# Six ternary tiles a group instead of eight: the last 24 are made during the output projection

## The chip, the cores and the metric

The kernel runs as one program on the 8 cores of one Trainium2 chip, each on its own 2048 of the 16384 token rows. The metric is the device time of the slowest core in microseconds. TensorE (PE in the rows) multiplies, VectorE (DVE), ScalarE (ACT) and GpSimd (POOL) do the rest, and SyncE (SP) issues most of the DMAs. Each engine runs its own program strictly in order, and the programs meet in semaphores.

## The reference

A pre-norm transformer layer: attention with a sparse mask, then a feed-forward part whose weights are rounded to three values.

```python
x = x + attn(layernorm(x), Wq, Wk, Wv, Wo)      # 16 heads of 64, 64-token blocks + 16 global keys
x = x + ffn(layernorm(x), w_gate, w_up, w_down) # 1024 -> 4096 -> 1024
# in ffn, for each weight:
scale = 1.0 / clip(mean(abs(w)), 1e-05)
wq    = clip(round(w * scale), -1.0, 1.0) / scale
# for each activation: round to 127 steps of its row's maximum
```

The mean of |w| runs over the whole matrix, so every weight matrix (three of 4 million fp32 values, 48 MB together) is read twice: once for the sum, once to be rounded.

## The kernel before, in words

**Projections.** 24 groups, `g` = 0 to 23, make V, Q and K in turn (`"VQK"[g % 3]`) for eight slices `u = g // 3`. A group is a Strassen-like scheme of seven products, steps `s` = 0 to 6, of four fp32 matmuls each (each shows as two records). The weights of a group, 1 MB, are loaded by POOL's queue (`w_load`), POOL makes sums of them (`w_sums`), and VectorE and ACT evacuate the products (`evac`; L910 and L905 for intermediate sums, L921 for final ones). Within V groups from `u` = 1 on, PE also does the attention of the slice before: `scores`, `p_transposes`, `values`, with VectorE's `row_max` and `row_sum`, ACT's exponential and copies, POOL's `normalise` (L1498) and `ctx_store`, which writes the context to HBM. The attention of the last slice runs in pair 0 of the output projection.

**Ternary tiles.** Beside this runs the work on the feed-forward weights in tiles of 128 x 1024 fp32, numbered 0 to 191: 0 to 95 are the first reading (ACT sums |w|, groups 0 to 11), 96 to 191 the second (groups 12 to 23). `tiles_at(g, s)` says which tile stands at which step. A tile of the second reading is loaded by SP (L337, 512 KB) into one of four buffers `tr`, scaled by VectorE (L1076, semaphore `tn_d`), reduced to its sign as fp8 by ACT (L1389, `tn_a`) into one of four buffers `to`, and stored by SP (L342, 128 KB). SP loads three tiles ahead; a load waits until the tile four before it has left ACT:

```python
if i >= 4:
    e.wait_ge(tn_a, i - 3)
e.dma_start(tr[i % 4][:, 0:1024], tern_src(i % 96)).then_inc(t_ld[i % 4], 16)
```

**Output projection.** Eight pairs, `i` = 0 to 7, of 256 token rows, again seven products (L707). POOL loads the context `cx` (1 MB, L1519), makes its sums (`cx_sums`, L1528 to L1538) and adds partial sums (`o_adds`, L1596 to L1602). Wo comes in four loads of 1 MB issued by POOL at steps 1 to 4 of group 23 (L1582); VectorE makes two sums of it behind the evacuation of group 23's step 6 (L1157, L1164). `o_evac` (L1092, L1096, L1102, L1109) adds each product to the residual `xr`; PE's step 6 of a pair waits for the evacuation of its step 4. From pair 1 on VectorE also normalises and rounds the two row blocks of the pair before, in three parts each (`ln2`: statistics L853 to L858; normalise, maximum, scale L1125 to L1140; round L1146), in steps 0 to 5; PE transposes them in steps 3 and 6 (L755). SP writes the pair's result `x1` and loads the next residual behind it.

**Feed-forward.** `f_load(n)` brings the fp8 weights, 2 MB a call (gate and up). In the kernel before `f_load(0)` stands in front of pair 2's store, `f_load(1)` in front of pair 7's, the others behind pair 7. Then follow sixteen row blocks with gate and up (L782) and down (L804). The buffers `wg0` and `wu0` that `f_load(0)` fills lie on the attention buffers; the normalised rows `xn2` and `aq` lie on the tile buffers `tr`, so that the first normalisation waits for all tiles.

What sets the order around the change is these loops alone, written out by hand for each engine; there is no planner.

## Time and profile before

| | |
|---|---|
| median of 3 runs | 1717.52 us (1713.22 to 1889.51) |
| the profiled execution | 1711.06 us |
| its span, slowest core (4) | 1709.5 us |
| spans of the cores | 1700.5 to 1709.5 us |
| PE, busy | 1637.8 us (96%) |
| VectorE, ACT, POOL, busy | 786.6, 539.0, 326.7 us |
| DMA | 218.01 MB, mean 128 GB/s |

The time of an execution is that of the slowest core with what lies around its span. One of the three runs was in a disturbed state of the chip and is far above the others. Busy times are shares of the whole span; what a change in a stage is worth is read from that stage. Projections fill about 30 to 770 us, the output projection 770 to 997, the feed-forward part the rest.

### The profile page before, as it was taken

The numbers are of one execution on the slowest core, as the hardware profiler recorded it, in microseconds if no ns is written. First come the engines' busy times: TensorE is split into PE (matmuls) and PEld (weight loads), VectorE is DVE, ScalarE is ACT, GpSimd is POOL, SyncE is SP. The second block draws the span as 40 slices with busy tenths as digits, with TensorE's granted clock in tenths as the row PEclk, the third lists the DMA queues.
The fourth block names the chain that finished last, engine by engine and source line by source line (L and its number), as shares of the span: only waits on it lengthen the run. The fifth ranks groups of instructions, "written<-read, shape, count | busy, mean of one in ns | idle before, by whom it ended". The sixth has DMA issues, their size and how long they took to land.

```text
span 1709.5 us, 24704 instructions; the slowest of 8 cores (1700.5 to 1709.5 us)
## 1 busy us (share of the span) xinstructions
PE 1637.8 (96%) x8290; PEld 792.1 (46%) x8290; DVE 786.6 (46%) x1466; ACT 539.0 (32%) x866; POOL 326.7 (19%) x282
## 2 busy tenths in 40 slices
PE   4999999998999999997999999999999999999996
PEld 3445454544545454543444444444444444444443
DVE  6223232346353444544566664444444444444443
ACT  2434454443444454542111122222222222222221
POOL 3313232324222233325444300000000000000000
PEclk9999999998999999998999999999999999999999
DMA  7666757473887979694434460000000000000000
GB/s 244 198 202 162 216 152 241 132 225 122 204 274 157 280 183 265 185 287 182 123 145 144 148 223 24 26 25 25 26 25 25 25 25 25 25 25 25 26 25 25
DMA packets 64314, 218.01 MB, mean 128 GB/s; under 512 B 7088, under 2 KB 19632, under 8 KB 59072
## 3 DMA queue, kind: packets, MB, share of 16 engines
q1 hardware_dynamic: 54176, 166.75, 32.0%
q0 software_dynamic: 9408, 48.24, 10.0%
q10 hardware_dynamic: 608, 1.45, 0.3%
q8 instruction: 70, 1.15, 0.3%
q14 instruction: 52, 0.43, 0.1%
HBM read 176.57 MB, written 37.75 MB: 125 GB/s over the span
## 4 chain that ended last, share of the span: by engine, by line
PE 82%; DMA 8%; issue 3%; POOL 2%; DVE 2%; ACT 1%; DVEq 1%; SPq 0%; ACTq 0%; POOLq 0%
PE pb L462 27%; PE pb L782 25%; PE pb L804 13%; PE pb L707 10%; DMA tr<-wu 2%; PE pb L564 2%; PE pb L842 2%; DMA wb<-wq 2%; PE pb L545 1%; DMA tr<-wd 1%; DMA xin<-x 1%; DMA ctx_scr<-ct 1%; DMA tr<-wg 1%; PE pb L526 1%; POOL sb L1498 1%
## 5 line engine op out<-in xcount | busy, mean ns | idle before, releaser
L462 PE MATMUL pb<-xw,wb 128*128 128x512 f32 x1344 | 617.3, 602 | 8.9 <-POOL xw L1492 6.7
L462 PEld LDWEIGHTS pb<-xw,wb 128*128 128x128 f32 x1344 | 243.8, 192 | 263.3 <-issue 259.6
L804 PE MATMUL pb<-wd,hqt 128*128 128x512 fp8e4 x1024 | 241.9, 379 | 8.5 <-ACT hqt L1446 7.0
L782 PE MATMUL pb<-wu,aqt 128*128 128x512 fp8e4 x1024 | 243.4, 381 | 2.2 <-DVE sc L1242 2.2
L782 PE MATMUL pb<-wg,aqt 128*128 128x512 fp8e4 x1024 | 242.1, 379 | 2.0 <-ACT sil L1434 1.2
L707 PE MATMUL pb<-wo,cx 128*128 128x512 f32 x448 | 199.5, 597 | 0.3 <-DVE xr L1109 0.3
L1446 ACT COPY hqt<-pb 128x512 bf16<-128x512 bf16 x128 | 74.9, 585 | 375.3 <-PE pb L842 375.3
L804 PEld LDWEIGHTS pb<-wd,hqt 128*128 128x128 bf16 x1024 | 99.5, 98 | 128.6 <-issue 9.8
L782 PEld LDWEIGHTS pb<-wu,aqt 128*128 128x128 bf16 x1024 | 100.4, 98 | 124.0 <-issue 4.2
L1389 ACT ACTIVATE to<-tr,cf 128x1024 fp8e4<-128x1024 f32 x96 | 109.2, 1147 | 117.3 <-DVE tr L1076 117.1
L782 PEld LDWEIGHTS pb<-wg,aqt 128*128 128x128 bf16 x1024 | 95.1, 98 | 94.9 <-issue 3.1
L1434 ACT ACTIVATE sil<-pb,sc 128x512 f32<-128x512 f32 x128 | 87.8, 687 | 154.4 <-PE pb L782 154.3
L707 PEld LDWEIGHTS pb<-wo,cx 128*128 128x128 f32 x448 | 83.1, 191 | 95.5 <-issue 95.1
L1237 DVE SCALAR_TENSOR_TENSOR hhb<-pb,sc,sil 128x512 f32<-128x512 f32 x64 | 47.9, 749 | 140.8 <-PE pb L782 140.8
L1076 DVE TENSOR_SCALAR tr<-tr,sc 128x1024 f32<-128x1024 f32 x96 | 78.0, 821 | 70.5 <-DMA tr<-wu 29.8
L1237 DVE SCALAR_TENSOR_TENSOR hha<-pb,sc,sil 128x512 f32<-128x512 f32 x64 | 47.9, 749 | 134.0 <-PE pb L782 126.2
L1380 ACT ACTIVATE tr<-tr 128x1024 f32<-128x1024 f32 x96 | 100.7, 1051 | 21.1 <-DMA tr<-wg 8.3
L1204 DVE TENSOR_SCALAR hq<-yt 128x512 bf16<-128x512 f32 x128 | 54.7, 427 | 21.4 <-PE pb L842 2.1
L1498 POOL TENSOR_TENSOR sb<-sb,sc 128x640 f32<-128x640 f32 x32 | 43.0, 1344 | 107.3 <-DVE sc L950 106.8
L1251 ACT ACTIVATE sc<-sc 128x1 f32<-128x1 f32 (+1 forms) x33 | 6.7, 203 | 179.8 <-DVE sc L858 179.8
L921 DVE TENSOR_TENSOR vt<-pb,u 128x512 f32<-128x512 f32 x24 | 16.6, 692 | 90.0 <-PE pb L462 90.0
L1470 POOL TENSOR_TENSOR wb<-wb 128x512 f32<-128x512 f32 x24 | 30.6, 1274 | 142.1 <-DMA wb<-wk 77.7
(134 smaller groups left out, 1429.8 us busy)
## 6 DMA issues: line engine op xcount, KB each, us to landing
tr<-wg SPq DMA_DIRECT2D x64, 512.0 KB, 6.0
tr<-wu SPq DMA_DIRECT2D x64, 512.0 KB, 6.7
tr<-wd SPq DMA_DIRECT2D x64, 512.0 KB, 5.5
wb<-wv POOLq DMA_DIRECT2D x8, 1024.0 KB, 8.2
wb<-wq POOLq DMA_DIRECT2D x8, 1024.0 KB, 8.3
wb<-wk POOLq DMA_DIRECT2D x8, 1024.0 KB, 14.4
ctx_scr<-ct POOLq DMA_DIRECT2D x32, 256.0 KB, 5.8
cx<-ctx_scr POOLq DMA_DIRECT2D x8, 1024.0 KB, 10.6
```

The source lines that it names most:

```text
L462: mi = t.matmul(pb[BANK[bank]][:, 0:512], wt_[:, off:off + 128], xw[:, a_slot * 2048 + kc * 512: a_slot * 2048 + (kc + 1) * 512], start=fi ...
L707: mi = t.matmul(pb[BANK[bank]][:, 0:512], cx[i % 2][:, off:off + 128], wo7[:, w0:w0 + 512], start=(kc == 0 and s in (0, 1, 3, 4)), stop=(k ...
L782: mi = t.matmul(pb[bank][:, 0:512], aqt[:, kc * 2048 + c * 128: kc * 2048 + (c + 1) * 128], wt_[n // 2][:, kc * 1024 + (n % 2) * 512: kc * ...
L804: mi = t.matmul(pb[4 + half][:, 0:512], hqt[j % 3][:, q * 128:(q + 1) * 128], wd[kc // 8][:, (kc % 8) * 1024 + half * 512: (kc % 8) * 1024 ...
L1076: v.tensor_scalar(tr[i % 4][:, 0:1024], tr[i % 4][:, 0:1024], mw[:, 3 + k:4 + k], CMAG, ALU.mult, ALU.add).then_inc(tn_d, 1)
L1204: v.tensor_single_scalar(hq[n % 4][:, 0:512], yt[n % 2][:, 0:512], -CMAG, ALU.add).then_inc(hq_d, 1)
L1237: v.scalar_tensor_tensor(hsl, pb[2 + n % 2][:, 0:512], sgu[:, 2 * c + 1:2 * c + 2], sil[j % 3][:, 0:512], ALU.mult, ALU.mult)
L1380: a.activation(buf, buf, AF.Abs, accum_out=absac[:, i:i + 1]).then_inc(tn_a, 1)
L1389: a.activation(to[i % 4][:, 0:1024], buf, AF.Sign, bias=negc, saturate=False).then_inc(tn_a, 1)
L1434: a.activation(sil[j % 3][:, 0:512], pb[n % 2][:, 0:512], AF.Silu, scale=sgu[:, 2 * c:2 * c + 1]).then_inc(si_a, 1)
L1446: a.copy(hqt[k % 3][:, 0:512], pbh[6 + n % 2][:, 0:512]).then_inc(ht_a, 1)
L1498: p_.tensor_tensor(ap, ap, sc_bcast(221 + 8 * (q % 2), 8), ALU.mult).then_inc(nm_g, 1)
```

## The change

- `tiles_at`: from group 12 on one tile stands at each of steps 1 to 6, so that groups 12 to 23 handle tiles 96 to 167.
- `tiles_at_o`: tiles 168 to 191 stand at steps 0, 2, 3 and 5 of pairs 1 to 6, behind the other work of the step on VectorE and ACT. On SP a pair's loads and stores stand ahead of its x1 store.
- The normalised rows 0 to 11 use `xn2` and `aq` in two new sets of buffers on the attention buffers; 12 to 15 use the old ones. VectorE's wait for all tiles moves from row block 0 to row block 12. Block 0 waits for the last values and context stores instead.
- `f_load(0)` moves from pair 2 to pair 7, with a wait for transpose 12; `f_load(1)` loses its own wait.
- ACT waits for the last tile stores ahead of the feed-forward part.

```diff
 def tiles_at(g, s):
-    if g == 12:
-        return ([], [96, 97], [98], [99], [100], [101], [102, 103])[s]
+    if g >= 12:
+        return [96 + (g - 12) * 6 + s - 1] if s else []
     return [g * 8 + s] if s < 6 else [g * 8 + 6, g * 8 + 7]
+def tiles_at_o(i, s):
+    return [164 + i * 4 + (0, 2, 3, 5).index(s)] if 1 <= i <= 6 and s in (0, 2, 3, 5) \
+        else []
...
+        def set_of(c):
+            return c % 2 + (2 if c >= 12 else 0)
...
-        xn2 = (at("xn2a", [128, 1024], F32, o_tern),
-               at("xn2b", [128, 1024], F32, o_tern + 4 * KB))
-        aq = (at("aqa", [128, 1024], BF16, o_tern + 8 * KB),
-              at("aqb", [128, 1024], BF16, o_tern + 10 * KB))
+        xn2 = [at("xn2%d" % k, [128, 1024], F32, off) for k, off in enumerate(
+            (o_att, o_att + 4 * KB, o_tern, o_tern + 4 * KB))]
+        aq = [at("aq%d" % k, [128, 1024], BF16, off) for k, off in enumerate(
+            (o_att + 8 * KB, o_att + 10 * KB, o_tern + 8 * KB, o_tern + 10 * KB))]
...
                 for i in range(NP):
-                    if i == 2:
+                    for s in range(7):
+                        for k in tiles_at_o(i, s):
+                            if nxt < 192:
+                                tern_load(nxt)
+                                nxt += 1
+                            tern_store(k)
+                    if i == 7:
                         for p in range(4):
                             e.wait_ge(to_st[p], 16 * 24)
-                        for p in range(2):
-                            e.wait_ge(ct_st[p], 16 * 16)
+                        e.wait_ge(pAq, 12)
                         f_load(0)
-                    if i == 7:
-                        e.wait_ge(pO, 49)
                         f_load(1)
                     e.wait_ge(o_d, 6 * i + 6)
...
                     elif part == 1:
                         v.wait_ge(l2_a, c + 1)
-                        if c < 2:
+                        if c == 0:
+                            v.wait_ge(pPV, 32)
+                            for k in range(2):
+                                v.wait_ge(ct_st[k], 16 * 16)
+                        if c == 12:
                             v.wait_ge(tn_a, 192)
...
                         elif s < 6:
                             ln2(2 * (i - 1) + s // 3, s % 3)
+                        for k in tiles_at_o(i, s):
+                            tern(k)
...
                             if s == 0 and i >= 2:
                                 aq_evac(2 * (i - 2) + 1)
+                        for k in tiles_at_o(i, s):
+                            tern_sign(k)
                 for c in range(17):
                     for n in range(8):
                         j = 8 * c + n
                         if c == 0 and n == 0:
                             aq_evac(13)
+                            for k in range(4):
+                                a.wait_ge(to_st[k], 16 * 24)
```

`tern` and `tern_sign` are VectorE's and ACT's work on a tile of the second reading, as it stood inside the group loops (L1074 to L1078 and L1383 to L1391), made into functions.

## Rows read from the trace of the kernel before

**Rows 1.** The page's header and a group of its part 5.

```profile
span 1709.5 us, 24704 instructions; the slowest of 8 cores (1700.5 to 1709.5 us)
L1389 ACT ACTIVATE to<-tr,cf 128x1024 fp8e4<-128x1024 f32 x96 | 109.2, 1147 | 117.3 <-DVE tr L1076 117.1
```

**Rows 2.** Stretches: us, PE, PEld, DVE, ACT, POOL, PEclk, DMA share, GB/s.

```profile
125.00:405.00 280.00, 276.88 (x1573) 138.23 (x1572) 101.71 (x192) 127.44 (x245) 79.01 (x74) 0.99 0.65 190
422.00:818.00 396.00, 376.56 (x2182) 187.20 (x2179) 182.70 (x297) 173.75 (x213) 132.21 (x111) 0.99 0.79 220
425.00:745.00 320.00, 311.04 (x1735) 154.52 (x1735) 149.88 (x245) 149.75 (x184) 98.13 (x85) 1.00 0.84 224
845.00:995.00 150.00, 149.66 (x424) 68.06 (x424) 98.31 (x192) 19.26 (x42) 56.20 (x43) 1.00 0.41 140
```

**Rows 3.** PE's waits, 425 to 745 us: total, times, longest.

```profile
PE pb L545 <- POOL sb L1498: 4.3, 3, 1.4
PE pb L564 <- ACT pts L1300: 2.4, 2, 1.4
PE pb L462 <- DVE u L910: 2.2, 3, 1.6
```

**Rows 4.** DMA: Q loads 125 to 405; queue 1 and Q loads 425 to 745.

```profile
wb<-wq POOLq DMA_DIRECT2D x3, 1024.0 KB, 6.6
...
q1 hardware_dynamic: 24397, 55.63, 62.6%
...
wb<-wq POOLq DMA_DIRECT2D x3, 1024.0 KB, 9.2
```

**Rows 5.** Timelines of PE and DVE; DMA 752 to 776; load issued 758.9.

```profile
781.25 0.69 PE L518 MATMUL pb<-cb 128*128 128x320 bf16 x2 [9.14 <-DVE kt L921]
...
773.37 1.59 DVE L1076 TENSOR_SCALAR tr<-tr,sc 128x1024 f32<-128x1024 f32 x1 [5.61 <-DMA tr<-wd]
779.33 0.75 DVE L1076 TENSOR_SCALAR tr<-tr,sc 128x1024 f32<-128x1024 f32 x1 [4.37 <-DMA tr<-wd]
...
783.12 2.29 DVE L1164 TENSOR_TENSOR wo<-wo 128x2048 f32<-128x2048 f32 x1 [0.24 <-DVE wo L1157]
...
DMA packets 1999, 7.83 MB, mean 326 GB/s; under 512 B 204, under 2 KB 724, under 8 KB 1492
...
wo<-wo POOLq DMA_DIRECT2D x3, 1024.0 KB, 16.9
tr<-wd SPq DMA_DIRECT2D x3, 512.0 KB, 16.1
...
DMA to landing us min/median/max: 20.3/20.3/20.3
```

**Rows 6.** Pair 3 in the timelines of DVE, POOL and PE.

```profile
884.63 0.69 DVE L1102 TENSOR_TENSOR u<-pb,u 128x512 f32<-128x512 f32 x1 [1.10 <-PE pb L707]
...
888.37 1.79 DVE L1140 TENSOR_SCALAR xn2b<-xn2b,sc 128x1024 f32<-128x1024 f32 x1
890.37 0.69 DVE L1109 TENSOR_TENSOR xr<-pb,xr 128x512 f32<-128x512 f32 x1 [0.21 <-issue]
...
882.77 1.26 POOL L1531 TENSOR_TENSOR cx<-cx 128x512 f32<-128x512 f32 x1
...
884.67 10.52 PE L707 MATMUL pb<-wo,cx 128*128 128x512 f32 x24
```

**Rows 7.** Pair 2: DVE, PE, landing of the cx load of 845.1.

```profile
859.62 1.68 DVE L1125 TENSOR_SCALAR xn2b<-xr,sc 128x1024 f32<-128x1024 f32 x1
...
866.48 3.67 PE L707 MATMUL pb<-wo,cx 128*128 128x512 f32 x8 [0.34 <-DVE xr L1109]
...
DMA to landing us min/median/max: 12.9/12.9/12.9
```

**Rows 8.** Landing of the context store of 819.4; DVE in pair 1.

```profile
DMA to landing us min/median/max: 3.0/3.0/3.0
...
823.51 0.81 DVE L1125 TENSOR_SCALAR xn2a<-xr,sc 128x1024 f32<-128x1024 f32 x1 [0.74 <-ACT sc L1253]
```

More of the change, by code:

```diff
@@ L755, in aq_transposes @@
                         mi = t.transpose(pbh[4 + c % 2][:, kc * 128:(kc + 1) * 128],
-                                         aq[c % 2][:, kc * 128:(kc + 1) * 128], eyeb)
+                                         aq[set_of(c)][:, kc * 128:(kc + 1) * 128], eyeb)
                     mi.then_inc(pAq, 1)
@@ L939, in row_max, with tern @@
                     mi.then_inc(sub_d, 1)
+                def tern(i):
+                    k = (i - 96) // 32
+                    v.wait_ge(t_ld[i % 4], 16 * (i // 4 + 1))
+                    v.tensor_scalar(tr[i % 4][:, 0:1024], tr[i % 4][:, 0:1024],
+                                    mw[:, 3 + k:4 + k], CMAG,
+                                    ALU.mult, ALU.add).then_inc(tn_d, 1)
                 def row_sum(q):
@@ L1073, in _ @@
                             if i >= 96:
-                                k = (i - 96) // 32
-                                v.wait_ge(t_ld[i % 4], 16 * (i // 4 + 1))
-                                v.tensor_scalar(tr[i % 4][:, 0:1024],
-                                                tr[i % 4][:, 0:1024],
-                                                mw[:, 3 + k:4 + k], CMAG,
-                                                ALU.mult, ALU.add).then_inc(tn_d, 1)
+                                tern(i)
                 def o_evac(i, s):
@@ L1115, in ln2 @@
                     xb = xr[i % 3][:, cc * 1024:(cc + 1) * 1024]
-                    xn = xn2[c % 2][:, 0:1024]
+                    xn = xn2[set_of(c)][:, 0:1024]
                     mr = maxa[:, c:c + 1]
@@ L1145, in ln2 @@
                             v.wait_ge(pAq, c - 1)
-                        v.tensor_single_scalar(aq[c % 2][:, 0:1024], xn, -CMAG,
+                        v.tensor_single_scalar(aq[set_of(c)][:, 0:1024], xn, -CMAG,
                                                ALU.add).then_inc(aq_d, 1)
@@ L1294, in evac, with tern_sign @@
                                proj_src(kind, pb[0][:, 0:512])).then_inc(ev_a, 1)
+                def tern_sign(i):
+                    a.wait_ge(tn_d, i - 95)
+                    if i == 96:
+                        a.wait_ge(cf_ld, 16)
+                    if i >= 100:
+                        a.wait_ge(to_st[i % 4], 16 * ((i - 96) // 4))
+                    a.activation(to[i % 4][:, 0:1024], tr[i % 4][:, 0:1024], AF.Sign,
+                                 bias=negc, saturate=False).then_inc(tn_a, 1)
                 def p_evac(q, sub):
@@ L1376, in _ @@
                         for i in tiles_at(g, s):
-                            buf = tr[i % 4][:, 0:1024]
                             if i < 96:
+                                buf = tr[i % 4][:, 0:1024]
                                 a.wait_ge(t_ld[i % 4], 16 * (i // 4 + 1))
@@ L1383, in _ @@
                             else:
[L1384 to L1391 removed]
+                                tern_sign(i)
                 def aq_evac(c):
```

8 lines of the change are left out of this document (removed).

## The prediction, as it was made before the changed kernel was run

> **What bounds the kernel now.** I read the page's header first: the span is 1709.5 us, on the slowest of cores that end between 1700.5 and 1709.5 [rows 1]; this core's rows are used throughout. Then the table by stage, where TensorE (PE) fills nearly all of every stretch, so only a wait of PE's is worth anything [rows 2]. A stretch of 280 us of the first ternary pass (absolute sums, eight tile loads a group, no stores) has a DMA share of 0.65 and PE idle for 3.1 us; 320 us of the second pass (loads and stores) have 0.84 and 9.0 us idle; the output projection has 0.41 and 0.3. The waits of the second pass are 4.3 us for a softmax normalisation on POOL, 2.4 for a copy of probabilities on ACT and 2.2 for VectorE, 8.9 together [rows 3]. They follow the DMA, not the arithmetic: the Q weights, which POOL waits for between two normalisations, land in 9.2 us instead of the first pass's 6.6 [rows 4].
>
> The largest wait, 9.14 us, ends at 781.25, in pair 0 of the output projection [rows 5]. The last two ternary tiles stand in VectorE's program ahead of the last K evacuation (L921), the two sums of Wo and the first row maximum. Tile 190 lands at 773.3 and tile 191 at 779.3, 20.3 us after its issue, because five loads of 1 MB on POOL's queue share the DMA engines with them, at 326 GB/s in all. The K evacuation follows behind it, at 780.0, though PE was through with the group at about 770.4 (the wait began at 772.1, after four matmul records of 0.43 us, as 24 in 10.52 [rows 6]).
>
> **Second pass, 6 tiles instead of 8 a group.** A tile is a load of 0.52 MB and a store of 0.13 on SP's queue, which carried 55.6 MB in the 320 us [rows 4]. Three quarters are 41.7; with the other queues' 16 (224 GB/s times 320 us, less 55.6) that is 57.8 MB, or 181 GB/s against 190 in the first pass's stretch. SP's share of 62.6% becomes 47%, with the others' 21% some 0.68, the first pass's 0.65 [rows 2]. The quarter of the tile work that leaves VectorE and ACT here (1.15 us a tile on ACT [rows 1]) lies beside PE. So the 8.9 us should nearly go. Bounds: 0 (they have another cause) and 8.9. I take 7.5, near the upper end since the first pass at equal load has none of these waits, less something because stores of 1 KB rows stay in the mix.
>
> **Start of pair 0.** In group 23 the new order handles tiles 162 to 167 and, three ahead, loads 165 to 170: one load more than before beside the Wo loads. A load is issued when the tile four before it has left ACT; for 167 that is tile 163, of step 2. Step 1 ends at 753.2 (five steps of 3.44 us before 770.4); evacuation, tile and sign take 0.7, 0.75 and 1.15 us, with gaps: asked for at about 756.5. The three old loads of this time took 16.1 us at the median [rows 5], so tile 167, the only one left ahead of the K evacuation, comes near 772.7. K evacuation at 774.2, first Wo sum (2.3 us, like the second) until 776.5. The second sum needs the last Wo load, issued at 760.7 when step 4 begins, 16.9 us to landing: 777.6. With 2.29 us it ends at 779.9, where now it ends at 785.4: 5.5 us earlier, and row maximum, softmax, POOL's chain and PE's transposes hang on that. The stall isn't removed but replaced by two, of some 2 us for tile 167 and 2 for Wo. Bounds: 2.5 us, if 167 takes the 20.3 of tile 191, and 9.6, if neither load is late (770.4 and three VectorE operations: 775.8). After its last store SP issues three xr loads from 775, behind tiles 168 to 170; they are wanted 15 us later and that covers them.
>
> **Pairs 1 to 6, four tiles each.** VectorE is busy 98.3 of 150 us there and ACT 19.3 [rows 2], in pairs of 25; 3.3 and 4.6 us a pair more fit in volume. The place matters. PE's step 6 waits for the evacuation of step 4, which in VectorE's program stands behind the second half of a normalisation. In pair 3 that evacuation ends at 891.06, and PE, whose step 4 starts at 884.67, wants it at 891.55: 0.5 us of slack [rows 6]. Tiles a, b and d (steps 0, 2, 5) fall where VectorE would wait for PE anyway and its lateness is made up before step 4. Tile c (step 3) has the 1.10 us ahead of 884.63. It comes at 883.5, while POOL's L1531 runs until 884.03.
>
> Such a meeting costs time: L1140, a tensor_scalar of the tile's size, took 1.79 us where the tile's own took 0.75 [rows 5, 6]. So c ends near 884.7 if POOL is on time and costs nothing; if tile b has pushed POOL's adds back by 0.8 us, c ends 0.7 late, 0.2 beyond the slack. The Trainium skill, SBUF — State Buffer, section "Who interferes with whom", says that VectorE and GpSimd share a port pair under an exclusive lock; by that rule each added operation may stand still for a whole add of 1.26 us, and the row, with 1.04 us lost, agrees.
>
> On the DMA side 24 tiles add 15.7 MB to the 21 MB of these 150 us (140 GB/s), and 2 MB of feed-forward weights leave: 232 GB/s, like the second pass of before. The nearest row for a late cx load is pair 2, where those 2 MB stand on SP's queue now: cx took 12.9 us, POOL waited for it, L1125 took 1.68 us, and PE waited 0.34 [rows 7]. I take 0.6 us a pair (0.34, and 0.26 for tile c), 3.6 in all, and give back pair 2's 0.3: +3.3. Bounds: 0, since every piece has a gap, and 3 us a pair, below. ACT's tile of step 0 delays the copy of step 0 by 1.2 us; PE needs that copy two steps (6.9 us) into the pair, and it is done by 5.7.
>
> **The edits with one answer.** Normalised rows 0 to 11 move into the attention buffers, with new waits in pair 1 for the last context stores and values; behind them stand all evacuations of pair 1. The last store was issued at 819.4 and landed in 3.0 us, before VectorE arrives at 823.5 [rows 8]: nothing, and up to 2 us if the heavier traffic makes it 3 us slower. The first feed-forward load waits for transpose 12 and goes out near 971.7 with the second, behind 1 MB of x1: 5.2 MB at 326 GB/s are done by 988, and PE wants them at 996.6: hidden, with 8 us to spare. SP's x1 stores and xr loads stand behind tile stores that are done a step earlier.
>
> **The sum.** −7.5 −5.5 +3.3 = −9.7 us on the profiled execution's own 1711.06 us (span 1709.5). That run stands 6.5 below the median shown, 1717.52, and 2.2 below the lowest, 1713.22; the middle of those two is 1715.4. From there: 1705.7, and I say 1705.
>
> **Rivals.** (A) Both loads early: six tiles a group leave no backlog on SP's queue when the Wo loads start, Wo lands by 773.5, and the second pass loses all its waits: −8.9 −9.6 +1 = −17.5, 1698. Against: from 752 to 776 the engines are full with work that doesn't shrink [rows 5]. (B) Half of it: tile 167 is as late as 191 was (−2.5) and the second pass keeps half its waits, since the Q load is part of a burst at the start of a V group (−4); with +3.3 that is −3, 1712. That the change removes nothing lasting, 1715, belongs here. (C) Slower: in pairs 1 to 6 a late cx load and tile c together put step 4 back. With cx 3 us later than in pair 2, POOL's sums end 19 us into the pair and its last add 1.7 later; two VectorE operations of the normalisation lose 1 us each to the adds, and the evacuation of step 4, wanted 21.1 us into the pair, ends near 24: 3 us × 6 = 18, less 13.0 = +5, 1720. It decides from 2.2 us a pair. For it: a slack of 0.5 us. Against: pair 2 with its 2 MB more paid 0.34. The rule of the Trainium skill named above, applied to c and to both long instructions of step 4, speaks for this case.
>
> **How the numbers follow.** Forecast 0.57, its own range 1700 to 1711; A 0.14, B 0.20, C 0.07, anything else 0.02. The range reaches down into A and up through B: 1695 to 1715. Two per cent, about what a measurement of this kernel can tell from no change, are 34 us; PE's whole idle time from 422 to 818 is 19.4 [rows 2], so faster by over 2% has 0.01, slower 0.02 (C at twice its price), the rest lies within.
>
> **What would show it.** Groups 13 to 23: under 2 us of PE waits, Q loads near 7 us, DMA share near 0.68. Pair 0: two waits of about 2 us in place of 9.14; L1164 starts when Wo lands. Pairs: PE waits of some tenths at step 6 behind L1109. Feed-forward: no wait for weights. I am wrong if pair 0 still begins with a wait above 6 us, if the V groups keep theirs, or if pairs grow by over 2 us.

## The result, and the profile after

The changed kernel takes **1699.75 us**, the median of 6 runs (lowest 1697.17), against 1714.45 of the kernel before beside it (median of 6, lowest 1709.93). The ratio of the two is **0.9908, with a 95% interval from 0.9892 to 0.9923**: 0.9% faster, inside the 2% called the same. In the runs left out of the ratio here and of the ranges in the experiments, one die or both ran at a lower clock, and so did two cores in the profiles of e5 (6 and 7) and e6 (2 and 3), ahead of group 12 alone. Four runs of the changed kernel are kept, from 1697.17 to 1700.39 us.

The profiled execution took 1697.17 us; its span is 1695.6 us, on core 1, and the cores lie between 1686.6 and 1695.6. The header of its page:

```profile
span 1695.6 us, 24708 instructions; the slowest of 8 cores (1686.6 to 1695.6 us)
```

It answers to [rows 1]: every core ends earlier, the slowest by 13.9 us. In the kernel after the tile's VectorE operation is L958, its sign on ACT L1324, the final K evacuation L935, the two Wo sums L1177 and L1184, the output projection's evacuations L1108 to L1125, normalise and scale L1145 and L1160, POOL's normalisation of the softmax L1526 and its sums of the context L1556 to L1566.

To see where the time went I took, for each core, the start of PE's first record in each stage, and the differences. "Before" is the profiled execution of the kernel before, "again" the same changed kernel, run later on chip C of the experiments. Means of 8 cores in us, and the slowest core's span:

```
                    group 12  groups 13-23  pair 0  pairs 1-6  slowest span
before                49.4       318.9       49.9     150.3       1709.5
after                 48.2       311.7       44.7     151.1       1695.6
after, again          48.2       311.6       44.9     151.4       1696.1
before, core 4        50.4       319.6       49.6     150.8
after,  core 1        48.6       311.6       45.5     152.7
```

Pair 7 takes 26.0 us in both kernels, the feed-forward part 711.8 before and 711.6 after. On the slowest cores the differences are -9.8 in groups 12 to 23, -4.1 in pair 0, +1.9 in pairs 1 to 6, -0.3 before group 12, and -1.7 in the feed-forward part (712.9 against 711.2, a step that some cores of either kernel show and others don't): together the 13.9. The last 1.7 are a matter of which core was the slowest and no gain of the change: on average the feed-forward part differs by 0.2.

**Second pass.** Busy times of two stretches (PE, PEld, VectorE, ACT, POOL, then granted clock, DMA share, GB/s), core 1 after:

```profile
415.00:735.00 320.00, 319.77 (x1819) 159.54 (x1818) 137.64 (x235) 129.00 (x166) 101.11 (x89) 0.99 0.71 182
833.00:980.00 147.00, 146.28 (x417) 66.52 (x416) 117.14 (x211) 41.11 (x62) 59.62 (x43) 1.00 0.66 222
```

PE idles 0.2 us in 320 where it idled 9.0 [rows 2], and the view of waits has no line for this stretch; before it had three causes [rows 3]. The DMA share fell from 0.84 to 0.71, the rate from 224 to 182 GB/s. SP's queue and the Q weight loads in the same stretch (packets, MB, share; then count, size, median us from issue to landing):

```profile
q1 hardware_dynamic: 18595, 42.16, 51.4%
...
wb<-wq POOLq DMA_DIRECT2D x3, 1024.0 KB, 8.1
```

SP's queue carries 42.2 MB instead of 55.6, and the Q weights land in 8.1 us instead of 9.2 [rows 4]. The second line of the two stretches shows the output projection: VectorE is at 80% there and PE idles 0.7 us.

**Start of pair 0.** All waits of PE from 735 to 990 (total, count, longest), and VectorE's timeline (start, duration, [idle before it and what ended that]), both core 1:

```profile
PE pb L532 <- DVE kt L935: 5.1, 1, 5.1
PE pb L721 <- DVE xr L1125: 2.0, 2, 1.3
PE pb L559 <- POOL sb L1526: 1.3, 1, 1.3
PE pb L796 <- DVE xr L1125: 0.8, 1, 0.8
```

```profile
765.12 0.75 DVE L958 TENSOR_SCALAR tr<-tr,sc 128x1024 f32<-128x1024 f32 x1 [5.91 <-DMA tr<-wd]
765.79 0.68 DVE L935 TENSOR_TENSOR kt<-pb,u 128x512 f32<-128x512 f32 x1
766.39 2.28 DVE L1177 TENSOR_TENSOR wo<-wo 128x2048 f32<-128x2048 f32 x1
768.91 2.29 DVE L1184 TENSOR_TENSOR wo<-wo 128x2048 f32<-128x2048 f32 x1 [0.24 <-DVE wo L1177]
```

The 9.14 us of [rows 5] are 5.1. VectorE stands idle for tile 167 alone; between the two Wo sums there is no wait, since Wo had landed.

The end of the second Wo sum tells the length of pair 0. It comes 15.2 us after the pair's start on core 4 before and 11.1 on core 1 after, and on all 16 cores of these two profiles, the pair then lasts another 34.4 to 34.5 us. What the start is worth is therefore read from that sum.

### The profile page after: what moved, and what is told of

Its sections match the earlier page's. It is cut to its first block, busy times and chain, and to the rows that moved or that the text cites. A ratio compares the mean times of both kernels' runs of the same rounds, so it can differ in the third digit from the quotient of the medians.

```text
span 1695.6 us, 24708 instructions; the slowest of 8 cores (1686.6 to 1695.6 us)
## 1 busy us (share of the span) xinstructions
PE 1635.2 (96%) x8290; PEld 791.5 (47%) x8290; DVE 792.7 (47%) x1466; ACT 538.2 (32%) x866; POOL 330.5 (19%) x282
## 4 chain that ended last, share of the span: by engine, by line
PE 89%; DMA 3%; DVE 3%; issue 2%; POOL 1%; ACT 1%; DVEq 1%; ACTq 0%; SPq 0%; POOLq 0%
PE pb L476 33%; PE pb L796 25%; PE pb L818 13%; PE pb L721 9%; PE pb L578 2%; PE pb L856 2%; PE pb L559 2%; DMA xin<-x 1%; PE pb L540 1%; DMA tr<-wd 1%; PE pb L606 1%; DMA xr<-x 1%; POOL xw L1517 1%; DVEq L869 1%; PE pb L619 0%
## 5 line engine op out<-in xcount | busy, mean ns | idle before, releaser
L1324 ACT ACTIVATE to<-tr,cf 128x1024 fp8e4<-128x1024 f32 x96 | 110.3, 1148 | 173.2 <-DVE tr L958 173.2
L958 DVE TENSOR_SCALAR tr<-tr,sc 128x1024 f32<-128x1024 f32 x96 | 84.6, 885 | 8.8 <-DMA tr<-wd 8.6
L1526 POOL TENSOR_TENSOR sb<-sb,sc 128x640 f32<-128x640 f32 x32 | 41.7, 1303 | 102.5 <-DVE sc L971 102.2
L935 DVE TENSOR_TENSOR vt<-pb,u 128x512 f32<-128x512 f32 x24 | 16.6, 692 | 90.1 <-PE pb L476 90.1
L919 DVE TENSOR_TENSOR u<-pb,e 128x512 f32<-128x512 f32 x24 | 16.5, 689 | 87.7 <-PE pb L476 87.3
```

Source lines behind the costliest of these rows:

```text
L958: v.tensor_scalar(tr[i % 4][:, 0:1024], tr[i % 4][:, 0:1024], mw[:, 3 + k:4 + k], CMAG, ALU.mult, ALU.add).then_inc(tn_d, 1)
L1324: a.activation(to[i % 4][:, 0:1024], tr[i % 4][:, 0:1024], AF.Sign, bias=negc, saturate=False).then_inc(tn_a, 1)
L1526: p_.tensor_tensor(ap, ap, sc_bcast(221 + 8 * (q % 2), 8), ALU.mult).then_inc(nm_g, 1)
```

## The experiments

"Chip A" to "chip C" are three chips; kernels on one chip share their runs of the kernel before. The second pass and the pairs are compared by the table's method.

**e1: three quarters of the bytes, the order of before.** From the kernel before; tiles keep their places, eight a group. Each load brings 704 of 1024 columns (with the store three quarters of the bytes) and VectorE works on these 704 alone; the rest of a tile is left out.

```diff
+                    n = 1024 if i < 96 else 704
-                    e.dma_start(tr[i % 4][:, 0:1024],
-                                tern_src(i % 96)).then_inc(t_ld[i % 4], 16)
+                    e.dma_start(tr[i % 4][:, 0:n],
+                                tern_src(i % 96)[:, 0:n]).then_inc(t_ld[i % 4], 16)
...
-                                v.tensor_scalar(tr[i % 4][:, 0:1024], ...
+                                v.tensor_scalar(tr[i % 4][:, 0:704], ...
```

> Kernel before, with one change: in the second reading a tile's load brings 704 of its 1024 columns (0.36 MB instead of 0.52), the store stays whole, so a tile moves 0.75 of its bytes as six tiles do of eight. VectorE scales 704 columns, ACT's sign still works on 1024 elements (it reads 320 columns twice). Part of the computation is left out: 320 columns of each tile are not rounded. Eight tiles a group, and their places, stay. Theory (bytes on the DMA engines are late, and so Q weights, context stores and tiles): PE's 8.9 us of waits between groups 13 and 23 fall under 2 us, the wait at the start of pair 0 falls from 9.1 us to about 5, span -11 to -14 us. Rival (number and places of the tiles on VectorE and ACT make them): waits stay above 5 us, span -3 us or less.

Measured on chip A: 1702.21 to 1705.48 us in four runs, ratio 0.9919 [0.9894, 0.9945]. Groups 13 to 23 take 313.4 us, pair 0 48.8, pairs 1 to 6 150.4, the slowest span is 1703.5. Against the profile of before that is 5.5 of the 7.2 us which groups 13 to 23 give in the changed kernel. On the slowest core one wait is left from 425 to 745, and it is again the normalisation (first line; the second is the stretch):

```profile
PE pb L546 <- POOL sb L1503: 3.7, 1, 3.7
425.00:745.00 320.00, 316.26 (x1744) 157.44 (x1743) 134.35 (x245) 152.58 (x187) 93.11 (x86) 0.99 0.69 184
```

Both expectations were met only in part. The waits of the second pass stay above 2 us on this core, and the wait at the start of pair 0, expected near 5 us, is 9.3 there.

**e2: three quarters of the engines' work, all bytes.** From the kernel before; the loads and stores are whole, the VectorE and ACT operations of tiles 100 to 191 run on 768 of 1024 columns, and the last 256 aren't rounded.

```diff
+                                n = 1024 if i < 100 else 768
-                                v.tensor_scalar(tr[i % 4][:, 0:1024], ...
+                                v.tensor_scalar(tr[i % 4][:, 0:n], ...
-                                a.activation(to[i % 4][:, 0:1024], buf, AF.Sign,
+                                a.activation(to[i % 4][:, 0:n], buf[:, 0:n], AF.Sign,
```

> Kernel before, with one change: VectorE's scaling and ACT's sign work on 768 of a tile's 1024 columns in the second reading (tiles 100 to 191), loads and stores stay whole. Part of the computation is left out: the last 256 columns are not rounded. Engine work of the tiles falls to three quarters as in the changed kernel, bytes stay. Theory (bytes): PE's waits stay near 8.9 us in the second pass and 9 us at pair 0, span within 2 us of before. Rival (engine work): waits fall under 3 us and the span by 6 us or more.

Measured on chip A: 1710.46 us (median of 7, all from 1708.42 to 1711.33), ratio 0.9954 [0.9938, 0.9970]. Groups 13 to 23 take 317.9 us, 1.0 less than in the profile of before. PE's waits from 425 to 745 on core 4, the slowest:

```profile
PE pb L545 <- POOL sb L1500: 4.3, 3, 2.1
PE pb L462 <- DVE u L910: 3.8, 3, 1.6
PE pb L564 <- ACT pts L1301: 0.7, 1, 0.7
```

They add up to 8.8 us, as the 8.9 of [rows 3]. On this core, then, the waits don't go with the engines' work alone. But the ratio's whole interval lies below 1: less work on VectorE and ACT makes the kernel 0.5% faster, and I had put this work down as lying wholly beside PE.

**e11: the bytes alone**, run later because e1 had also shortened VectorE's operation. Loads of 704 columns from tile 104 on; VectorE and ACT do full 1024-column operations, VectorE reading the 704 loaded ones with an overlap, in place of the columns left out.

```diff
+                    n = 1024 if i < 104 else 704
+                    e.dma_start(tr[i % 4][:, 0:n],
+                                tern_src(i % 96)[:, 0:n]).then_inc(t_ld[i % 4], 16)
...
+                                        bass.AP(tr[i % 4], 0,
+                                                [[1024, 128], [192, 2], [1, 512]]),
```

> Kernel before; from tile 104 on a load brings 704 of 1024 columns, and VectorE and ACT keep their full work on 1024 elements (VectorE reads 320 columns twice and writes into the x buffers that are idle then). Part of the computation is left out: 320 columns of each tile are not rounded. With the kernel of 704 columns and that of 768 worked ones it splits the gain between bytes and engine work. Theory (bytes make most of it): span -8 to -12 against the kernel before, groups 13 to 23 at 312 to 315 us in the mean. Rival (engine work is at least half): -6 or less, groups 13 to 23 at 317 or more.

Measured on chip C: 1705.87 and 1707.43 us in the two runs kept, where the lowest of the kernel before are 1711.29, 1711.38, 1714.98 and 1716.08; the ratio, 0.998, also counts a run of 1730.63 us, and its interval, [0.9878, 1.0081], is too wide to decide. Groups 13 to 23 take 316.2 us, between what I had expected of the theory (312 to 315) and of its rival (317 or more), and pair 0 46.5. The stretch on its slowest core, as for e1:

```profile
425.00:745.00 320.00, 314.20 (x1743) 156.24 (x1743) 149.22 (x248) 152.09 (x186) 98.05 (x85) 1.00 0.71 185
```

Two things follow from e1, e2 and e11 together. First, the load on the DMA doesn't decide the waits alone: at nearly the same share and rate (0.69 to 0.71, 182 to 185 GB/s) PE idles 3.7 us in e1, 5.8 in e11 and 0.2 in the changed kernel, each on its slowest core; of the three, the changed kernel alone has fewer tiles a group. Second, how the gain divides isn't settled. By stage, against the one profile of before, bytes alone give 2.7 us, the engines' work alone 1.0, bytes with a shorter VectorE operation 5.5 and the change 7.2, which don't add up. By whole times, kernel before beside them, e1 and e2 give 0.8% and 0.5% where the change gives 0.9%, and e11 about 0.4% by its two runs and those four, which nearly do. The profile of before is one of its fastest executions (1711.06 us, where chip A's seven lie between 1713.59 and 1721.07), so the stage numbers of e1 and e2 are more likely too small than too large.

**e3: only the first feed-forward load moved**, from in front of pair 2's store to pair 7, in the kernel before.

```diff
-                    if i == 2:
+                    if i == 7:
                         for p in range(4):
                             e.wait_ge(to_st[p], 16 * 24)
...
                         f_load(0)
-                    if i == 7:
                         e.wait_ge(pO, 49)
                         f_load(1)
```

> Kernel before, with one part of the change alone: the first feed-forward load goes out in front of pair 7's store, beside the second one, instead of pair 2's. Theory: in pair 2 the cx load lands in about 10.5 us instead of 12.9, L1125 takes 0.8 us and PE's wait of 0.34 us goes; the feed-forward part starts without a wait for its weights, as long as their landing stays under 20 us. Span -0.3 us. Rival (4 MB in pair 7 land too late): PE waits for a DMA at L782, span +1 to +3 us.

One run on chip A: 1724.23 us. Pair 2 takes 25.0 us on all cores (25.6 before on cores 1 and 4), and the feed-forward part stays at 711.2 to 713.0: the load is hidden and the 0.3 us given back there were real (0.6 on the cores that had paid). The time is higher because groups 13 to 23, which come before the edit, took 316 to 335 us, on average 326. PE's waits from 425 to 760 on the slowest core:

```profile
PE pb L544 <- POOL sb L1497: 9.2, 3, 4.3
PE pb L461 <- DVE u L909: 5.9, 3, 2.3
PE pb L563 <- ACT pts L1299: 1.8, 3, 1.0
```

These are the three causes of [rows 3], 17.1 us with a fourth line of 0.2 instead of 8.9. With eight tiles a group the second pass isn't a fixed 319 us, and gains of 1 to 3 us read from one trace of before, as those of e2 and e11, are uncertain by that much.

**e4: the changed kernel without tiles 168 to 191** (their rows of the weights are not rounded; the waits that count tiles stop at 168, and the down weights of the last three quarters are loaded from the first quarter's place).

```diff
-    return [164 + i * 4 + (0, 2, 3, 5).index(s)] if 1 <= i <= 6 and s in (0, 2, 3, 5) \
-        else []
+    return []
```

> Changed kernel without the 24 tiles of pairs 1 to 6: no load, scaling, sign and store for tiles 168 to 191; the down weights of the last three quarters are loaded from the first quarter's place, so their result is wrong. It prices the tiles in the pairs. Theory: pairs 1 to 6 go back to 25.0 us each and PE's waits there to 0; span -1 to -2 us against the changed kernel, and pair 0 keeps a wait of 4 to 5 us, since its loads stand beside the Wo loads only in small part (tiles 168 to 170 are not loaded: at most 1 us earlier). Rival (pair 0's wait comes from tiles 168 to 170 on SP's queue): pair 0 loses its wait and the span falls by 5 us or more.

Measured on chip A: 1695.07 us (median of 4, from 1694.43 to 1695.66), ratio to before 0.9867 [0.9838, 0.9896]. Pairs 1 to 6 take 150.2 us, the floor of six times 25.0; the changed kernel's 151.1 are 0.9 above it on average and 2.5 on the slowest core. That is the price of the tiles there, context stores aside. What I hadn't expected is pair 0: 44.5 us on all eight cores, though the tiles' loads differ in lateness. Core 4, VectorE:

```profile
764.17 1.75 DVE L957 TENSOR_SCALAR tr<-tr,sc 128x1024 f32<-128x1024 f32 x1 [5.46 <-DMA tr<-wd]
```

The same operation takes 0.75 us alone. On the eight cores it starts between 1.0 and 3.5 us after the end of group 23, by when its tile landed, and ends 4.6 us after it on every one. With loads of different lateness and one end on all cores, something other than the load sets the end. The traces of the changed kernel name it. Core 4, POOL and VectorE, then core 7, POOL and VectorE, around the end of group 23:

```profile
757.45 0.94 POOL L1547 DMA_DIRECT2D cx<-ctx_scr  x1 [6.80 <-PE pb L476]
758.41 1.27 POOL L1562 TENSOR_TENSOR cx<-cx 128x512 f32<-128x512 f32 x1
759.63 1.27 POOL L1566 TENSOR_TENSOR cx<-cx 128x512 f32<-128x512 f32 x1
...
758.54 2.92 DVE L958 TENSOR_SCALAR tr<-tr,sc 128x1024 f32<-128x1024 f32 x1 [4.28 <-DMA tr<-wd]
761.38 0.68 DVE L935 TENSOR_TENSOR kt<-pb,u 128x512 f32<-128x512 f32 x1
```

```profile
756.19 0.93 POOL L1547 DMA_DIRECT2D cx<-ctx_scr  x1 [6.79 <-PE pb L476]
757.14 1.28 POOL L1562 TENSOR_TENSOR cx<-cx 128x512 f32<-128x512 f32 x1
758.37 1.27 POOL L1566 TENSOR_TENSOR cx<-cx 128x512 f32<-128x512 f32 x1
...
755.88 0.68 DVE L935 TENSOR_TENSOR kt<-pb,u 128x512 f32<-128x512 f32 x1
756.49 5.32 DVE L1177 TENSOR_TENSOR wo<-wo 128x2048 f32<-128x2048 f32 x1
```

On core 4 tile 167 had landed by 758.5, but its operation ran into POOL's two sums of pair 0's second context half and ended 0.6 us after them. On core 7 tile 167 was early, and the Wo sum met the same two adds: 5.32 us instead of 2.28. So 2.2 us are lost on core 4 and 3.0 on core 7 between the end of group 23 and the scores; pair 0 takes 44.5 us where the tile is held up (cores 0, 2, 3 and 4) and 43.4 on core 7. On cores 1, 5 and 6 the tile lands later than the adds end, and the load decides. POOL's adds take 1.27 us each and lose nothing. The kernel before had the same meeting, core 4, POOL:

```profile
771.91 1.27 POOL L1534 TENSOR_TENSOR cx<-cx 128x512 f32<-128x512 f32 x1
773.13 1.27 POOL L1538 TENSOR_TENSOR cx<-cx 128x512 f32<-128x512 f32 x1
```

Tile 190, which [rows 5] show starting at 773.37, took 1.59 us beside the second of them, where tile 191 took 0.75; it cost nothing there, since tile 191 landed later still. The Trainium skill, SBUF — State Buffer, section "Who interferes with whom", says that a VectorE instruction with two SBUF inputs, or one in a two-port mode, which tensor_scalar can enter, contends with a GpSimd instruction that reads SBUF, and that the one which starts first keeps the ports for all of its length. Core 4's tile lost 2.2 us of the 2.5 that both adds take, which agrees. Core 7's sum had begun 0.65 us ahead of the first add and should have made it wait; it lost 3.0 us itself and the adds nothing. There the measurement decides: POOL didn't yield. POOL's issue of a load, which had begun 0.3 us ahead of the sum, isn't what holds it: e12 below has that issue beside the sum and no adds, and the sum takes 2.28 us.

**e6: tile 167 moved from the last step of group 23 to step 5 of pair 0**, so that no load stands ahead of the K evacuation.

```diff
-        return [96 + (g - 12) * 6 + s - 1] if s else []
+        return [96 + (g - 12) * 6 + s - 1] if s and (g, s) != (23, 6) else []
...
+    if i == 0:
+        return [167] if s == 5 else []
```

> Changed kernel; tile 167 moves from step 6 of group 23, ahead of the last K evacuation, to step 5 of pair 0. Loads stay three ahead, so one fewer stands beside the Wo loads. Theory (tile 167 holds the K evacuation, by its landing or by POOL's cx sums that run until 4.2 us after the group's end): PE's wait for L935 of 4 to 5 us goes; the second Wo sum now starts when the last Wo load lands, 3.0 to 7.7 us after the group's end by core; pair 0 44.7 -> 42 us in the mean, 43.5 on the slowest. Span -1.5 to -2.5 against the changed kernel. Rival (the Wo loads hold pair 0 as my prediction had it): the wait moves whole to the Wo sum, pair 0 stays above 44, span within 0.7 us.

Measured on chip B: 1698.64 to 1700.64 us in four runs, ratio 0.9902 [0.9863, 0.9940], about that of the changed kernel. The wait for the K evacuation is gone, and yet pair 0 takes 44.8 us on average, where I had expected 42. Core 0, VectorE:

```profile
757.96 0.69 DVE L937 TENSOR_TENSOR kt<-pb,u 128x512 f32<-128x512 f32 x1 [2.74 <-PE pb L478]
758.57 5.46 DVE L1179 TENSOR_TENSOR wo<-wo 128x2048 f32<-128x2048 f32 x1
764.27 2.29 DVE L1186 TENSOR_TENSOR wo<-wo 128x2048 f32<-128x2048 f32 x1 [0.24 <-DVE wo L1179]
```

POOL's two adds run from 759.36 to 761.87 beside L1179. The Wo sum, 5.46 us instead of 2.28, gives 3.2 us of the earlier evacuation back, and it takes 5.46 on all eight cores. On core 1 the second sum also waited 3.39 us for the last Wo load and pair 0 took 47.8: the wait for Wo that I had predicted exists, behind the other.

A third thing takes a part here. On core 0 the second sum ends 8.9 us after the pair's start and on core 7 of the changed kernel too, but pair 0 takes 44.5 us on the one and 43.4 on the other. PE's granted clock shows the difference (core 0):

```profile
765.90:772.50 6.60, 5.68 (x39) 2.78 (x40) 3.38 (x7) 1.21 (x2) 1.93 (x2) 0.50 0.99 311
```

PE waits 4.3 us for the sum, and in that wait or just behind it it is granted 0.50 of its clock, 1.2 GHz instead of 2.4: for 6.8 us here, and for 3.4 on core 7 of the changed kernel and on core 5 of e6, which takes 43.4 as well. The kernel before has such a stretch of 10.2 us on every core, the changed one of 3.4 or 6.8. In those two it doesn't lengthen pair 0: core 3 of the changed kernel with 6.8 us of it and core 4 with 3.4 both take 44.5 us, as PE waits 4.2 us in all on the one and 5.4 on the other. In e6 it does: pair 0 ends 34.5 us after the second sum on core 5, but 35.2 to 35.8 on six others.

**e7: as e6, and SP holds tiles 167 to 169 and the first residual until Wo has landed.**

```diff
+                e.wait_ge(wo_ld[3], 16)
                 xr_load(0)
+                for i in range(167, 170):
+                    tern_load(i)
```

> As the kernel with tile 167 in pair 0, and SP holds its loads of tiles 167 to 169 and of the first three residuals until the last Wo load has landed: from the middle of group 23 POOL's queue has the DMA engines nearly alone. Theory (Wo lands late because SP's queue takes its share): the last Wo load lands in 10 to 11 us instead of 12.6 to 17.3, pair 0 falls to 40 us on every core, span -4 to -5 against the changed kernel. Rival (HBM or POOL's own queue limits the Wo loads): they land as late as before, pair 0 as with tile 167 late alone, 42 to 43.5 us; and the residuals, issued later, make VectorE wait for xr (L1112) in pair 0.

Inconclusive: one run kept on chip B, 1698.7 us, and no profile that can be compared. The edit is tried again in e12.

**e10: POOL's sums ahead of its next load.** In the changed kernel POOL issues `cx_load(1)`, which waits for the end of group 23, between the two sets of sums of pair 0's context. They change places, so the sums no longer fall on VectorE's Wo sums.

```diff
                 cx_sums(0, 0)
-                cx_load(1)
                 cx_sums(0, 1)
+                cx_load(1)
```

> Changed kernel with one edit on POOL: the second half of pair 0's cx sums stands ahead of the load of pair 1's cx instead of behind it, so it runs in POOL's idle time before the group's end. Theory (VectorE's tile 167 or its first Wo sum stands still until POOL's two cx sums end 4.2 us after the group's end, whatever has landed; 44.5 us on six of eight cores is that floor): the first Wo sum takes 2.3 us and tile 167 0.75, pair 0 falls from 44.5 to about 42 us where tile 167 lands within 2 us, and stays at 45 where it lands at 5; the core mean falls by 1.5 to 2.5. Span -1 against the changed kernel, as the slowest cores are those with late loads. Rival (the floor is tile 167's landing or the Wo load): pair 0 keeps 44.5 us.

Measured on chip C: 1697.77 and 1700.43 us in the two runs kept, beside 1697.68 of the changed kernel again; the ratio to before, 0.9859 [0.9675, 1.0043], is wide. The traces decide: pair 0 takes 41.4 to 42.0 us on cores 1, 2, 4 and 6 and 44.0 to 45.8 on the others, where tile 167 lands late; mean 43.3 against 44.9. Core 4, POOL and VectorE:

```profile
751.02 1.27 POOL L1562 TENSOR_TENSOR cx<-cx 128x512 f32<-128x512 f32 x1
752.25 1.72 POOL L1566 TENSOR_TENSOR cx<-cx 128x512 f32<-128x512 f32 x1
...
758.07 1.20 DVE L958 TENSOR_SCALAR tr<-tr,sc 128x1024 f32<-128x1024 f32 x1 [3.42 <-DMA tr<-wd]
759.79 2.28 DVE L1177 TENSOR_TENSOR wo<-wo 128x2048 f32<-128x2048 f32 x1
```

The sums are over 4 us before VectorE comes, and the Wo sum is back at 2.28 us. The floor of 44.5 was POOL's sums: the second Wo sum ends 2.6 us earlier than on core 4 of the changed kernel, pair 0 is 2.6 us shorter, and PE, whose longest wait is now 1.4 us, keeps its full clock. The whole kernel gains nothing by this alone, because the four cores with a late tile set the end.

**e5: the changed kernel without VectorE's wait for the context stores in pair 1** (SP's f_load waits for them instead).

```diff
                         if c == 0:
                             v.wait_ge(pPV, 32)
-                            for k in range(2):
-                                v.wait_ge(ct_st[k], 16 * 16)
```

> Changed kernel; VectorE's wait for the last context stores in pair 1 is taken from it and stands on SP ahead of the first feed-forward load, whose buffer alone overlaps the stored tiles. Theory (this wait is what lengthens pair 1 on some cores: 26.5, 26.1 and 25.9 us on cores 1, 3 and 5 against 25.0): pair 1 is 25.0 to 25.1 us on all cores, the mean over cores of pairs 1 to 6 falls from 151.1 to 150.6, span -0.5 to -1.5. Rival (pair 1 is long because tiles and a late cx load put VectorE back, as in pair 5): pair 1 keeps 26 us on some cores.

Measured on chip B: 1695.92 to 1700.09 us in five runs of nine; the ratio, 0.9904 [0.9879, 0.9929], also counts a sixth of 1720.71 us. Pairs 1 to 6 take 150.9 us on average instead of 151.1, and the longest pair 1 is 25.7 instead of 26.5. In the changed kernel the wait is there on core 1, and it costs 1.93 us of VectorE's time (rows of pair 1, then PE's, which waits for L1125 at step 6):

```profile
805.97 0.69 DVE L1125 TENSOR_TENSOR xr<-pb,xr 128x512 f32<-128x512 f32 x1 [4.02 <-PE pb L721]
...
811.20 0.81 DVE L1145 TENSOR_SCALAR xn<-xr,sc 128x1024 f32<-128x1024 f32 x1 [1.93 <-DMA ctx_scr<-ct]
...
816.60 1.75 DVE L958 TENSOR_SCALAR tr<-tr,sc 128x1024 f32<-128x1024 f32 x1
...
820.61 0.75 DVE L958 TENSOR_SCALAR tr<-tr,sc 128x1024 f32<-128x1024 f32 x1
...
825.38 1.79 DVE L1160 TENSOR_SCALAR xn<-xn,sc 128x1024 f32<-128x1024 f32 x1
827.38 0.69 DVE L1125 TENSOR_TENSOR xr<-pb,xr 128x512 f32<-128x512 f32 x1 [0.21 <-issue]
...
828.22 3.67 PE L721 MATMUL pb<-wo,cx 128*128 128x512 f32 x8 [1.32 <-DVE xr L1125]
```

The same core in e5:

```profile
807.30 0.69 DVE L1127 TENSOR_TENSOR xr<-pb,xr 128x512 f32<-128x512 f32 x1 [4.02 <-PE pb L723]
...
810.64 0.81 DVE L1145 TENSOR_SCALAR xn<-xr,sc 128x1024 f32<-128x1024 f32 x1
...
820.05 1.72 DVE L960 TENSOR_SCALAR tr<-tr,sc 128x1024 f32<-128x1024 f32 x1
...
827.80 0.69 DVE L1127 TENSOR_TENSOR xr<-pb,xr 128x512 f32<-128x512 f32 x1 [0.21 <-issue]
```

This core runs 1.33 us later in e5 (807.30 against 805.97 for the first evacuation shown). Counted from there, the normalisation comes 1.9 us earlier and L1127 only 0.9: tile c, now earlier too, meets POOL's adds and takes 1.72 us instead of 0.75. Pair 1 went from 26.5 to 25.6, just that 0.9. So on this core the wait costs about 0.9 us of pair 1; what makes up the other 0.6 isn't settled. Pair 1 of the changed kernel also varies between executions (see below), so the comparison of one core in two of them is an indication. And my expectation of 25.0 to 25.1 us on all cores missed: pair 1 still takes 25.6, 25.7 and 25.3 us on cores 1, 4 and 5.

**e8: tile c from step 3 to step 6.**

```diff
-    return [164 + i * 4 + (0, 2, 3, 5).index(s)] if 1 <= i <= 6 and s in (0, 2, 3, 5) \
+    return [164 + i * 4 + (0, 2, 5, 6).index(s)] if 1 <= i <= 6 and s in (0, 2, 5, 6) \
```

> Changed kernel; in pairs 1 to 6 the four tiles stand at steps 0, 2, 5 and 6 instead of 0, 2, 3 and 5, so no tile stands between the statistics of step 3 and the evacuation of step 3's product. Theory (tile c at step 3 starts while POOL's sums hold the shared port, takes 1.57 us and puts step 4 back by 0.34): evacuation of step 3 at 14.20 us into the pair on all cores unless tile b or the cx load is late, step 4's ends at 20.63 instead of 20.97, pairs 2 to 6 at 25.0 instead of 25.1 to 26.0; mean of pairs 1 to 6 151.1 -> 150.6, span -0.5 to -1. Rival (tile b and the cx load make the long pairs): pairs of 25.7 and 26.0 stay, span within 0.3.

Measured on chip B: 1699.69 and 1699.86 us in the two runs kept. Pairs 1 to 6 take 151.2 us on average, single ones up to 25.9. Nothing is gained: tile c in its step isn't what makes single pairs long. What does, on some cores and in some pairs, stays open.

**The changed kernel again**, on the chip of e10 to e12.

> The changed kernel itself, so that the next three stand beside it on one chip. Expected as before: span about 13 us under the kernel before, pair 0 at 44.5 us on the cores whose tile 167 lands early and 45 to 46 on the others.

Measured on chip C: 1697.68 us in the one run kept, span 1696.1, stage by stage within 0.3 us of the first profile on average (table above). Pair 1 is long on cores 3, 4 and 7 this time (26.5 to 27.0 us), where it was on cores 1, 3 and 5: what makes it long goes with the execution, not with the core.

**e12: e5, e7 and e10 together**, the version to which the experiments point.

> Changed kernel with four edits: cx sums first as above; tile 167 in pair 0; SP holds tiles 167 to 169 and the residuals until Wo has landed; the wait for context stores on SP. Theory (pair 0 is held in turn by tile 167, by the shared port and by the Wo load, and only all three together free it): last Wo load lands 0 to 2 us after the group's end, the second Wo sum ends at 5 to 6 us instead of 10 to 11, pair 0 is 39.5 to 40.5 us on all cores; span -4 to -6 against the changed kernel, 0.988 of the kernel before. Rival (HBM or POOL's queue limits the Wo loads): they land at 4 to 8 us as before, pair 0 at 42 to 44, span -1 to -2.

Measured on chip C: **1692.03, 1693.09 and 1693.6 us** in the three runs kept, beside 1697.68 of the changed kernel again there; its ratio to before is 0.9826, but with an interval of [0.9644, 1.0009] on this chip. Slowest span 1690.4 us against 1696.1. Pair 0 takes 40.1 us on four cores and 40.5 on average, against 44.9; groups 12 to 23 are unchanged (48.1 and 311.8). Core 0, VectorE, and POOL's issue of the next load:

```profile
756.77 0.69 DVE L943 TENSOR_TENSOR kt<-pb,u 128x512 f32<-128x512 f32 x1 [2.74 <-PE pb L484]
757.38 2.28 DVE L1183 TENSOR_TENSOR wo<-wo 128x2048 f32<-128x2048 f32 x1
759.91 2.29 DVE L1190 TENSOR_TENSOR wo<-wo 128x2048 f32<-128x2048 f32 x1 [0.24 <-DVE wo L1183]
...
757.23 0.93 POOL L1553 DMA_DIRECT2D cx<-ctx_scr  x1 [3.90 <-PE pb L484]
```

On this core no load and no add is in the way any more. On core 2 the second sum still waits 1.97 us for Wo, and pair 0 takes 41.9 us. e6 alone gave nothing and e10 alone 1.6 us of pair 0; together with the hold they give 4.4. Pair 0 again ends 34.4 us after the second sum on every core, and PE's clock stays full.

## Why the prediction was right, and where it wasn't

The time, 1699.75, lies in the range and 5 us below the 1705 forecast. The direction, and the places where the time goes and where it comes back, came out; several of the steps in between didn't.

**The starting point.** I took 1715.4 us for the kernel before; beside the changed one it measured 1714.45. One of the 5 us is that.

**Second pass: -7.5 said, -8.4 on average and -9.8 on the slowest core.** Direction and place are right: the load on the DMA fell to 182 GB/s (181 said) and PE's waits are gone. Two things were short. The sum was made for 425 to 745, and group 12, whose first half lies ahead of that, gained 1.2 us on average too; and 1.4 us were kept back for stores of short rows, for which the changed kernel shows no wait. The rule that waits follow the DMA and the engines' work costs nothing held only in part: e2 leaves the waits and still gains 0.5% of the time, and e1 and e11 bring the DMA down to the changed kernel's rate and keep 3.7 and 5.8 us of waits, where the first pass's 0.65 had been my reason to expect none. That 7.5 came out near 8.4 owes something to luck: the fewer tile operations, which I put at nothing, did a part of what I had ascribed to the bytes. The Q loads came to 8.1 us, not 7, without harm.

**Pair 0: -5.5 said, -5.2 on average and -4.1 on the slowest core.** The size is near, the step behind it is not. I had VectorE wait about 2 us for tile 167 and then 2 us for Wo. On core 1 tile 167 was asked for 13.3 us before the end of group 23, near the 13.9 that I had worked out, but took 18.1 us to land instead of 16.1; VectorE stood idle 5.91 us for it, and the wait for Wo, the second step, didn't occur, since Wo landed ahead of the second sum. On cores whose tile is in time, POOL's two sums hold VectorE back instead; that the average came so near was luck, from this floor of 44.5 us, which I had not seen. What I hung on the end of the second sum does hang on it: pair 0 is as much shorter as that sum ends earlier, 4.1 us on the slowest cores. I had named the meeting of VectorE and POOL for the pairs, where [rows 6] show it, and never asked who else POOL meets ahead of pair 0, though tile 190's 1.59 us stand in [rows 5]. The upper bound of 9.6 us, reached "if neither load is late", left it out as well; e6 tests that case and gains nothing, e12 reaches 9.4 us (49.9 to 40.5) only with POOL's sums out of the way.

**Pairs 1 to 6: +3.3 said, +0.8 on average and +1.9 on the slowest core.** The mis-sized term is 0.34 us a pair for a late cx load, copied from pair 2 of before [rows 7]. The loads came late as said (cx 13.0 us), but PE never waited for POOL's adds behind them: tile c's 1.57 us instead of 0.75 pushes the evacuation of step 4 from 20.63 to 20.97 us into the pair, where PE wants it at 21.16. The slack of 0.5 us shrinks to 0.2 and holds in most pairs; pairs 1 and 5 are 26.0 us and longer on some cores. Rival C needed 2.2 us a pair and got 0.1.

**The context-store wait: nothing said, up to 2 us as the bound.** It is 1.93 us of VectorE's time on core 1 and up to 0.9 us of pair 1 (e5). The step that failed is the store's landing, taken at the 3.0 us of [rows 8]. On core 1 after it is (store issued at 805.16):

```profile
ctx_scr<-ct POOLq DMA_DIRECT2D x1, 256.0 KB, 5.9
```

VectorE is ready at 809.3, 4.1 us after the issue as before, and the store lands at 811.1. In between SP has issued the x1 store (806.7) and, new in this place, a tile load (807.2); that these slow the store is not tested. The bound's case, 3 us slower and 2 us of wait, came out.

**The first feed-forward load** is hidden as said (in e3 the feed-forward part keeps its length, and the changed kernel's is 711.6 us against 711.8).

**Rival A**, 1698 us, came nearer in the time than the forecast, 1.8 us against 5.3. Its second-pass half happened, its pair-0 half didn't: Wo landed in time, and on core 7 tile 167 too, but the gain of 9.6 us didn't follow there either. The small price of the pairs (+1) that it assumed was right. That it came nearer is the sum of one right half, one right small term and a starting point 1 us too high, and doesn't show its mechanism.

## What to carry to other kernels

A bound of the kind "if nothing is late" has to be walked through on every engine that works at that moment: here the loads were cleared away, and two adds on POOL held VectorE in their place. When a stage takes one time on all cores though its inputs come at different times, look for an engine that it shares something with. Find the one operation from whose end the rest of the stage has a fixed length (here 34.4 us from the second Wo sum): it turns many waits into one number. Before a rule such as "the waits follow the DMA" carries a sum, compare two kernels at the same DMA rate. And a stage that is close to a limit of the DMA doesn't have one time: before calling an average gain small, look at how the stage varies between executions and cores.

## What the runs showed of the hardware that was not expected

A VectorE addition of two 128 x 2048 buffers takes 2.28 us by itself and 5.32 to 5.46 beside two POOL additions of 1.27 us, so it loses 3.0 to 3.2 us to work of 2.5; the POOL additions are not slowed. It began 0.65 to 0.8 us ahead of the first of them and ended 2.2 us after the second, nearly its whole length. A VectorE tensor_scalar of 128 x 1024 takes 0.75 us alone, 1.75 beside POOL's work in the pairs and 2.92 beside two whole additions; beside the issue of a load on POOL alone, it took 1.20 us on core 4 of e10 and 0.75 on core 1. After a wait of 4.0 us and more at the start of pair 0 the granted clock of TensorE was 0.50 for 3.4 to 10.2 us in the profiles of before and after, and after waits of 0.9 to 1.5 us (four cores of e10) it was not. The second pass at eight tiles a group took 319 us on average in one execution and 326 in another of the same instructions (e3, whose edit lies behind it), single cores 316 to 335; at six tiles a group the twenty-four cores of three executions, two of the changed kernel and e12, lie between 310.9 and 313.2.
